# Three groups' sums transposed by VectorE, 32 partitions at a time, instead of by TensorE

**Profile.** The page is one execution under the profiler, slowest core; times in us unless marked ns, Lnnn a source line. Parts: engine busy times, 40 slices in busy tenths (PEclk is TensorE's granted clock), DMA queues, the critical chain, the costliest instruction groups (busy, mean ns, idle before and its releaser), DMA issues.

```text
span 275.4 us, 3870 instructions
## 1 busy us (share of the span) xinstructions
PE 270.1 (98%) x1324; PEld 230.6 (84%) x1324; DVE 180.4 (66%) x381; ACT 118.6 (43%) x221; POOL 21.8 (8%) x63
## 2 busy tenths in 40 slices
PE   7899999999999999999999999999999999999995
PEld 7688888788788888888888888889999888888895
DVE  3695879463698389857468656459888655337374
ACT  3754242222555555353534422256625232475831
POOL 2400000258700000000100000000000000000000
PEclk9999999999999999999999999999999999999999
DMA  6940000004413402240000340000020020000022
GB/s 177 381 171 2 0 1 0 2 0 136 172 14 140 155 0 56 102 155 0 2 2 14 142 155 2 4 2 2 2 79 2 0 79 2 2 0 4 4 76 76
DMA packets 5503, 15.97 MB, mean 58 GB/s; under 512 B 1248, under 2 KB 2016, under 8 KB 4448
## 3 DMA queue, kind: packets, MB, share of 16 engines
q1 hardware_dynamic: 5184, 15.26, 15.6%
q10 hardware_dynamic: 288, 0.26, 0.3%
HBM read 13.42 MB, written 2.10 MB: 56 GB/s over the span
## 4 chain that ended last, share of the span: by engine, by line
PE 95%; DMA 2%; DVE 1%; SPq 0%; ACT 0%; issue 0%; DVEq 0%
PE mlp L750 16%; PE hid L750 16%; PE mlp L752 16%; PE mlp L751 16%; PE hid L751 15%; PE hid L752 15%; DMA w_raw<-in_w1s_dram 2%; PE mlp L786 1%; SPq L270 0%; DVE w_lo L645 0%; ACT w_hi L426 0%; DVE acc L739 0%; PE mlp L797 0%; DVE rows_lo L735 0%; PE hid L797 0%
## 5 line engine op out<-in xcount | busy, mean ns | idle before, releaser
L506 ACT ACTIVATE gelu<-hid,b 128x512 f32<-128x512 f32 x64 | 44.0, 689 | 90.1 <-PE hid L752 90.1
L714 DVE CAST h_hi<-gelu 128x512 fp32r<-128x512 f32 x88 | 37.5, 426 | 64.2 <-ACT gelu L506 63.8
L750 PE MATMUL hid<-x_hi,w_hi 128*128 128x512 f32 (+1 forms) x190 | 72.5, 382 | 0.8 <-DVE w_lo L645 0.8
L751 PE MATMUL hid<-x_lo,w_hi 128*128 128x512 f32 (+1 forms) x190 | 71.9, 378 | 0.0
L752 PE MATMUL hid<-x_hi,w_lo 128*128 128x512 f32 (+1 forms) x190 | 71.8, 378 | 0.0
L752 PE MATMUL mlp<-h_hi,w_lo 128*128 128x512 f32 (+1 forms) x176 | 66.3, 377 | 0.0
L750 PE MATMUL mlp<-h_hi,w_hi 128*128 128x512 f32 (+1 forms) x176 | 66.3, 377 | 0.0
L751 PE MATMUL mlp<-h_lo,w_hi 128*128 128x512 f32 (+1 forms) x176 | 66.3, 377 | 0.0
L716 DVE TENSOR_TENSOR h_lo<-gelu,h_hi 128x512 fp32r<-128x512 f32 x88 | 61.6, 700 | 3.0
L750 PEld LDWEIGHTS hid<-x_hi,w_hi 128*128 128x128 f32 x190 | 35.7, 188 | 7.5 <-DVE w_lo L645 1.2
L752 PEld LDWEIGHTS hid<-x_hi,w_lo 128*128 128x128 f32 x190 | 35.7, 188 | 6.2
(11 more groups left out here) (141 smaller groups left out, 203.8 us busy)
## 6 DMA issues: line engine op xcount, KB each, us to landing
w_raw<-in_w1e_dram SPq DMA_DIRECT2D x4, 1024.0 KB, 4.8
w_raw<-in_w2e_dram SPq DMA_DIRECT2D x4, 1024.0 KB, 4.9
acc<-in_xt_dram SPq DMA_DIRECT2D x3, 512.0 KB, 8.4
out_dram<-acc SPq DMA_DIRECT2D x6, 256.0 KB, 2.1
w_raw<-in_w1s_dram SPq DMA_DIRECT2D x3, 256.0 KB, 6.3
w_raw<-in_w2s_dram SPq DMA_DIRECT2D x1, 768.0 KB, 7.9
acc<-in_xt_dram SPq DMA_DIRECT2D x2, 256.0 KB, 3.3
out_dram<-acc SPq DMA_DIRECT2D x3, 128.0 KB, 2.0
```

The lines of the kernel that those rows point to most:

```text
L506: nc.scalar.activation(gelu[:, n % G_RING], hid_bank(n)[:], ACT.Gelu_apprx_tanh, bias=by).then_inc(gelu_ready, 1)
L714: v.tensor_copy(h_hi[:, n % H_RING], gelu[:, n % G_RING]).then_inc(h_hi_ready, 1)
L750: nc.tensor.matmul(to, s_hi, m_hi, start=first, stop=False)
L751: nc.tensor.matmul(to, s_hi, m_lo, start=False, stop=False)
```

**Old kernel.**

- median of 3 runs: 276.24 us (276.07 to 276.97)
- the profiled execution's own time, and its span: 277.21 us, 275.4 us
- PE busy: 270.1 us, 98% of the span
- DVE busy: 180.4 us, 66%
- ACT busy: 118.6 us, 43%
- chain that ended last: PE 95%, DMA 2%, DVE 1%
- granted TensorE clock: full in all 40 slices

**Computes.**

```python
# x: [2, 1024, 256]; 4 experts of hidden size 1024, the 2 best for each batch, and one shared expert
out = sum(w[b, e] * mask[e] * (gelu(x @ ew1[e] + eb1[e]) @ ew2[e] + eb2[e]) for e in chosen[b])
x = x + out + gelu(x @ sw1 + sb1) @ sw2 + sb2
w = weight * cond[:, None, :] / 16                  # [b, o, i]
w = w * rsqrt(sum(w * w, axis=2) + 1e-8)
E = x.reshape(b, 256, 1024)                         # a reshape, so four rows of x make one row of E
x = x + einsum("boi,bil->bol", w, E).reshape(b, 1024, 256)
```

**Patch.** The groups 0, 1 and 3 are transposed on DVE in 16 instructions each: each takes 32 partitions x 256 elements, transposes it by squares of 32x32, and writes 32 partitions of `rows` (or of `last_sums`) in SBUF. The calls are dealt out over the chunks of steps 7 to 11. `turn` on PE stays for group 2 alone and `turn_last` goes. ACT no longer copies the transposed sums of groups 0, 1 and 3 from PSUM. `conv(0)` stays at (9, 1); `conv(1)` moves from (10, 1) to (10, 6) and into the other PSUM bank pair.

```diff
+SQ = 32
+QUARTERS = P // SQ
+TURNS = [(0, 6), (1, 7), (3, 9)]
+TURNS_OF_ONE = QUARTERS * QUARTERS
+BY_VECTOR, TURN_OF_LAST = 2, 2
...
-        BANKS_READ_AT = {0: 7, 1: 8, 2: 10}
+        BANKS_READ_AT = {0: 7, 1: 9, 2: 10}
...
-            return {0: mlp[1], 1: mlp[0], 2: mlp[0]}[k][ic]
+            return {0: mlp[1], 1: mlp[1], 2: mlp[0]}[k][ic]
...
+            def high_rows(k):
+                act.wait_ge(squares_turned, TURNS_OF_ONE * (k + 1))
+                for c in range(IC):
+                    nc.scalar.activation(rows_hi[:, c], rows[:, c], ACT.Copy).then_inc(rows_hi_ready, 1)
...
-                     (8, 5): [(copy_rows, 0)], (9, 5): [(copy_rows, 1)], (11, 1): [(keep_last_sums, 0)], (11, 5): [(copy_rows, 2)]}
+                     (8, 3): [(high_rows, 0)], (10, 1): [(high_rows, 1)], (11, 5): [(copy_rows, 2)]}
...
+            def turn_squares(m, first_one, count):
+                grp, t = TURNS[m]
+                to = last_sums if m == TURN_OF_LAST else rows
+                dve.wait_ge(acc_ready, DC * (t + 1))
+                for n in range(first_one, first_one + count):
+                    at, of = divmod(n, QUARTERS)
+                    v.transpose(to[SQ * at:SQ * (at + 1)].rearrange("p i (r c q b) -> p q c r i b", r=RH, c=DC, q=QUARTERS)[:, of],
+                                acc[SQ * of:SQ * (of + 1), grp].rearrange("p c (r i m a) -> p m c r i a", r=RH, i=IC,
+                                                                          m=QUARTERS)[:, at]).then_inc(squares_turned, 1)
...
-                     (8, 5): [(low_rows, 0)], (9, 0): [(add_rows, 0)], (9, 5): [(low_rows, 1)], (10, 0): [(add_rows, 1)],
+                     (7, 4): [(turn_squares, 0, 0, 3)], (7, 5): [(turn_squares, 0, 3, 3)], (7, 6): [(turn_squares, 0, 6, 3)],
+                     (7, 7): [(turn_squares, 0, 9, 4)], (8, 0): [(turn_squares, 0, 13, 3)],
+                     (8, 5): [(low_rows, 0)], (9, 0): [(add_rows, 0)],
+                     (9, 1): [(turn_squares, 1, 0, 2)], (9, 4): [(turn_squares, 1, 2, 3)], (9, 5): [(turn_squares, 1, 5, 3)],
+                     (9, 6): [(turn_squares, 1, 8, 3)], (9, 7): [(turn_squares, 1, 11, 3)], (10, 0): [(turn_squares, 1, 14, 2)],
+                     (10, 1): [(low_rows, 1)], (10, 4): [(turn_squares, 2, 0, 3)], (10, 5): [(turn_squares, 2, 3, 3)],
+                     (10, 6): [(turn_squares, 2, 6, 3)], (10, 7): [(turn_squares, 2, 9, 3), (add_rows, 1)],
+                     (11, 0): [(turn_squares, 2, 12, 2)], (11, 1): [(turn_squares, 2, 14, 2)],
...
             def second_last(n, r):
...
-                    pe.wait_ge(last_sums_ready, IC * (r + 1))
+                    if r == 0:
+                        pe.wait_ge(y_ready, DC * BY_VECTOR)
+                    else:
+                        pe.wait_ge(gelu_ready, HC * T_LAST)
...
             def conv(k):
...
-                pe.wait_ge(rows_copied, IC * (k + 1))
+                if k >= BY_VECTOR:
+                    pe.wait_ge(rows_copied, IC)
+                else:
+                    pe.wait_ge(acc_ready, DC * (BANKS_READ_AT[k] + 1))
...
-                     (8, 6): [(turn, 0)], (9, 1): [(conv, 0)], (9, 6): [(turn, 1)], (10, 1): [(conv, 1)],
-                     (11, 1): [(turn_last, 0)], (11, 5): [(turn, 2)]}
+                     (9, 1): [(conv, 0)], (10, 6): [(conv, 1)], (11, 5): [(turn, 2)]}
```

More of the change, by code:

```diff
@@ L147, in build @@
         rows = sb("rows", [P, IC, HALF])
-        last_sums = sb("last_sums", [P, RH, IC, D])
+        last_sums = sb("last_sums", [P, IC, HALF])
         rows_hi = sb("rows_hi", [P, IC, HALF], F32R)
@@ L211, in build @@
         h_scaled = sem("h_scaled")
-        last_turned = sem("last_turned")
-        last_sums_ready = sem("last_sums_ready")
+        squares_turned = sem("squares_turned")
         last_rows_ready = [sem(f"last_rows_ready{r}") for r in range(RH)]
@@ L232, in t_bank @@
         def t_bank(k, ic):
-            return {0: mlp[1], 1: mlp[0], 2: mlp[0]}[k][ic]
-        def t_all(k, ic):
-            return t_bank(k, ic)[:, 0:PARTS[k][2] * D]
+            return {0: mlp[1], 1: mlp[1], 2: mlp[0]}[k][ic]
         def last_rows(r, ic):
@@ L433, in copy_rows @@
             def copy_rows(k):
-                _, r, rs, _ = PARTS[k]
-                to = in_rows(r, rs)
                 for c in range(IC):
-                    act.wait_ge(rows_in_psum, IC * k + c + 1)
-                    nc.scalar.activation(rows_hi[:, c, to], t_all(k, c), ACT.Copy).then_inc(rows_hi_ready, 1)
+                    act.wait_ge(rows_in_psum, c + 1)
+                    nc.scalar.activation(rows_hi[:, c], t_bank(k, c)[:], ACT.Copy).then_inc(rows_hi_ready, 1)
                 for c in range(IC):
                     act.wait_ge(rows_ready, IC * k + c + 1)
-                    nc.scalar.activation(rows[:, c, to], t_all(k, c), ACT.Copy).then_inc(rows_copied, 1)
+                    nc.scalar.activation(rows[:, c], t_bank(k, c)[:], ACT.Copy).then_inc(rows_copied, 1)
+            def high_rows(k):
+                act.wait_ge(squares_turned, TURNS_OF_ONE * (k + 1))
+                for c in range(IC):
+                    nc.scalar.activation(rows_hi[:, c], rows[:, c], ACT.Copy).then_inc(rows_hi_ready, 1)
             def add_biases(b, j):
@@ L469, in high_weights @@
                 last.then_inc(w_hi_ready, 1)
[L471 to L475, removed]
             def scale_high(n):
@@ L597, in sum_norm @@
                 v.tensor_scalar(norm_sq[:], norm_sum[:], 1.0 / D, EPS_NORM, ALU.mult, ALU.add).then_inc(norm_sq_ready, 1)
+            def turn_squares(m, first_one, count):
[7 more added lines that the diff above has]
+                                                                          m=QUARTERS)[:, at]).then_inc(squares_turned, 1)
             def low_rows(k):
-                _, r, rs, _ = PARTS[k]
+                if k < BY_VECTOR:
+                    dve.wait_ge(squares_turned, TURNS_OF_ONE * (k + 1))
                 for c in range(IC):
                     dve.wait_ge(rows_hi_ready, IC * k + c + 1)
-                    v.tensor_tensor(rows_lo[:, c, in_rows(r, rs)], t_all(k, c), rows_hi[:, c, in_rows(r, rs)],
-                                    ALU.subtract).then_inc(rows_ready, 1)
+                    of = rows[:, c] if k < BY_VECTOR else t_bank(k, c)[:]
+                    v.tensor_tensor(rows_lo[:, c], of, rows_hi[:, c], ALU.subtract).then_inc(rows_ready, 1)
             def add_rows(k):
@@ L609, in add_rows @@
                 dve.wait_ge(norm_ready, 1)
-                dve.wait_ge(rows_copied, IC * (k + 1))
+                if k >= BY_VECTOR:
+                    dve.wait_ge(rows_copied, IC)
                 for c in range(DC):
@@ L719, in _ @@
                         add_step(t - 1, j - LAG + 1)
-                    for what, arg in after.get((t, j), []):
-                        what(arg)
+                    for what, *of in after.get((t, j), []):
+                        what(*of)
                     for load_n, block_from in HIGH_FROM.items():
@@ L725, in _ @@
             dve.wait_ge(y_ready, DC * len(PARTS))
+            dve.wait_ge(squares_turned, TURNS_OF_ONE * len(TURNS))
             for r in range(RH):
@@ L728, in _ @@
                 for c in range(IC):
-                    dve.wait_ge(last_sums_ready, IC * r + c + 1)
-                    v.tensor_tensor(rows[:, c, last_cols(r)], last_rows(r, c), last_sums[:, r, c],
+                    v.tensor_tensor(rows[:, c, last_cols(r)], last_rows(r, c), last_sums[:, c, last_cols(r)],
                                     ALU.add).then_inc(last_rows_added, 1)
@@ L777, in turn @@
                 b, r0, rs, t = PARTS[k]
-                if k > 0:
-                    pe.wait_ge(y_ready, DC * k)
+                pe.wait_ge(y_ready, DC * k)
                 pe.wait_ge(acc_ready, DC * (BANKS_READ_AT[k] + 1))
@@ L788, in turn @@
                             last.then_inc(rows_in_psum, 1)
[L790 to L798, removed]
             def second_last(n, r):
@@ L837, in conv @@
                             last.then_inc(conv_ready, 1)
-            bank_read = {2: (logits_ready, 1), 3: (coef_ready, 1), 9: (y_ready, DC), 10: (y_ready, 2 * DC)}
+            bank_read = {2: (logits_ready, 1), 3: (coef_ready, 1), 9: (y_ready, DC)}
             after = {(2, 2): [(logits, 0)], (3, 1): [(spread_coef, 0)],
-                     (8, 6): [(turn, 0)], (9, 1): [(conv, 0)], (9, 6): [(turn, 1)], (10, 1): [(conv, 1)],
-                     (11, 1): [(turn_last, 0)], (11, 5): [(turn, 2)]}
+                     (9, 1): [(conv, 0)], (10, 6): [(conv, 1)], (11, 5): [(turn, 2)]}
             EXPERT_LOADS = [(3, j) for j in (2, 3, 4, 5)]
```

**After the run.** The kernel now needs 0.95% less time.

The changed kernel takes 274.06 us (median of 4 runs, 273.66 to 274.43) against 276.37 us of the kernel before in the same runs (276.07 to 276.97). The ratio is 0.9905, with a 95% interval of 0.9887 to 0.9922, so it is faster by 0.8 to 1.1%.

What follows compares the result with a forecast made beforehand. PE was taken to bound the kernel, busy 98% of the span; three turns of about 0.85 us leave it, 2.5 us, with DVE's added 17 us still delivered in time: likeliest 273.8 us, 2.4 us less, range 273.0 to 275.6 us.

Steps and rivals of the forecast that it cites:

- A turn costs PE 0.85 us, three cost 2.5 us: In PE's order, eight transposes delay the following matmuls by about 0.85 us; removing three such turns saves 2.5 us.
- ACT's copies and the moved convolution are not on the path: The convolutions stay on PE, and the PSUM copies ACT loses were not on the path; no size given.
- A square, that is one of DVE's transposes of 32x256, costs 0.35 us, 17 us in all: On DVE, 48 added single-operand transposes take 0.35 us each, estimated from 0.42 us for 256 elements per partition.
- DVE falls behind by some 1.5 us in step 9, and a slack of 2.9 us at chunk (9, 4) holds that: Over (9, 2) to (9, 7) DVE lags some 1.5 us; PE reads (9, 4)'s split 2.9 us after its end.
- At 0.8 us for a square it would be 278 us: At 0.8 us or more per DVE transpose, PE waits some 4 us in step 9 and step 7 to 8: about 278 us.

**Why the prediction was right.**

The main cause, outright: PE bounds this kernel, 24 transposes left its order, and each turn of eight held 0.8 to 0.9 us there. With the 24 transposes put back on PE and the rest of the change kept, the kernel took 276.68 us, the time of before (ratio 1.0006, 0.9993 to 1.0018); without them it takes 274.06 us.

- *A turn costs PE 0.85 us, three cost 2.5 us.* Right. It was read from the distance of starts (0.79 us to the next matmul, and 0.08 us lost at that one), not from the transposes' durations in the records, 272 to 274 ns each, which overlap. The traces show steps of 0.79, 0.87 and 0.90 us where the turns stood, 2.48 us in all. The forecast of 273.8 us takes off 2.4 us of them; the measured time is 274.06 us, 2.3 us less than before.
- *ACT's copies and the moved convolution are not on the path.* Right: both stayed as changed in the run with the 24 transposes back on PE, which took 276.68 us, as long as the kernel before.
- *A square, that is one of DVE's transposes of 32x256, costs 0.35 us, 17 us in all.* Too small: it takes 436 ns, 20.9 us. The step that failed is the guess that one operand is cheaper than two; the kernel before's row of 0.42 us for as many elements in each partition would have been the better estimate. The Trainium skill bears on this: its page "VectorE: DVE Perf Modes", in the section on the fixed extra latency of SBUF sources, gives (N + 151) / 0.96 ns for an fp32 `tensor_tensor` addition of N elements. By this formula of the Trainium skill 256 elements in each partition are an estimate of 424 ns, and the traces agree, with 421 ns for a `tensor_tensor` subtraction; the transpose, to which the Trainium skill doesn't apply it, took 436 ns.
- *DVE falls behind by some 1.5 us in step 9, and a slack of 2.9 us at chunk (9, 4) holds that.* Right that it holds, but the 1.5 us came near by luck. The slack is the time from the end of a chunk's split on DVE to PE's reading of it. The 2.9 us were read well: with the squares left out (9, 4) has 2.9 us, and with them 2.8 us (208.41 to 211.20), since most squares of that step come behind it. From (9, 2) to (10, 0) the slack then fell from 3.4 to 1.8 us, by 1.6 us; without the squares (10, 0) has 4.9 us. Two errors cancelled. DVE took 14.8 us between the ends of these two splits instead of the 13.3 us that the prediction's terms add up to, for a chunk with three squares lasts it 2.6 us (starts at 209.85 and 212.43). PE took 13.2 us between reading the two instead of 11.9 us: it reads a chunk three places later, so the last four are read in step 10, where a chunk lasts PE 2.35 us and not 1.9 us. No time was lost: without the squares the kernel took 274.19 us and PE's starts moved by 0.03 us.
- *At 0.8 us for a square it would be 278 us.* The mechanism was right and its size was not. With each square done twice, 0.83 us of DVE for the pair, the kernel took 284.81 us. The prediction had PE wait some 4 us in steps 7 to 9. PE lost 2.4 us in step 8, but then 6.0 us in step 10 and 2.7 us in step 11, where it waited to turn group 2. Lateness is carried on: DVE idles for only 0.3 us from 183 to 230 us in the changed kernel, and with each square done twice chunk (9, 1), ahead of step 9's squares, is left with 1.6 us of slack where the changed kernel has 3.5 us.

**What to carry to other kernels.**

Where one engine is busy throughout, price a removal by the distance of its neighbours' starts, and check the receiving engine by its worst run of chunks without idle time, not by its share: what it falls behind there adds up until it next idles. Set against it the pace at which the results are read, which can be that of the next stage. Compare the same instruction's start in both traces ahead of and behind each edit; that separates the change from differences of the start. An experiment that puts work back needs its own waits looked at, for a wait can cost as much as the work (here 0.9 us beside 0.85 us).

**What the runs showed of the hardware.**

A DVE transpose of 32 partitions x 256 fp32 elements took 436 ns, no less than the 421 ns of a subtraction on 128 partitions x 256. A transpose of more partitions in one instruction wasn't run, so what it would cost is not shown. A PE transpose of 128x128 fp32 is recorded with 272 to 274 ns, but eight in a row took PE 0.79 us up to the next matmul, about 0.1 us each. The second transpose of the same square, right behind the first, took 394 ns; why wasn't tried.
